# Adding the second aggregate in TensorE's PSUM bank with an identity product, instead of on VectorE

**Profiler page.** One profiled execution on the slowest core, in us unless ns is written; L12 is line 12 of the kernel. 1 busy time (PEld: TensorE's weight loads), 2 busy tenths in 40 slices (PEclk: granted clock), 3 DMA queues, 4 the chain that ended last, 5 costly groups with the idle time before them and its releaser, 6 DMA issues.

```text
span 2513.5 us, 50839 instructions
## 1 busy us (share of the span) xinstructions
PE 2347.6 (93%) x13720; PEld 2027.7 (81%) x13720; DVE 2045.1 (81%) x5816; ACT 1142.3 (45%) x2664; POOL 1265.3 (50%) x999
## 2 busy tenths in 40 slices
PE   5999989999999799999999999899988888988896
PEld 4888778888888688888888888798888888888885
DVE  4877768777777777777777777699999999999998
ACT  3333333333333222222222222377777777777775
POOL 3224554444444233333333333367777777777777
PEclk9999999999999899999999999999999999999998
DMA  9996776676433233333333343467666666666673
GB/s 348 403 403 165 218 190 210 216 245 214 99 84 74 69 84 88 90 88 84 83 84 85 84 136 83 121 205 240 234 234 234 234 234 234 234 240 233 234 248 115
DMA packets 178173, 452.67 MB, mean 180 GB/s; under 512 B 23850, under 2 KB 82762, under 8 KB 178054
## 3 DMA queue, kind: packets, MB, share of 16 engines
q1 hardware_dynamic: 134470, 396.21, 45.4%
q0 software_dynamic: 40864, 52.68, 11.8%
q10 hardware_dynamic: 2720, 2.62, 0.3%
HBM read 259.02 MB, written 192.42 MB: 180 GB/s over the span
## 4 chain that ended last, share of the span: by engine, by line
PE 58%; DVE 20%; issue 16%; POOL 3%; DMA 1%; DVEq 1%; ACT 0%; SPq 0%; POOLq 0%; ACTq 0%
PE psM L620 51%; DVE dst_row L1119 6%; DVE cst L1140 5%; DVE dst_row L1111 4%; PE psT L569 2%; PE psT L594 2%; DVE cmv L1151 2%; POOL agg L487 2%; PE psS L583 1%; PE psS L581 1%; DVE cnr L1134 1%; DVE loB L878 1%; DVE cnr L1125 1%; POOL cr L473 1%; DVE loA L878 1%
## 5 line engine op out<-in xcount | busy, mean ns | idle before, releaser
L981 DVE SCALAR_TENSOR_TENSOR xg<-psM,cw,xg 128x256 f32<-128x256 f32 x1568 | 684.3, 478 | 355.9 <-PE psM L620 353.1
L620 PE MATMUL psM<-basis_hi,hiA 128*128 128x512 f32 x1960 | 796.3, 406 | 22.9 <-DVE loA L878 22.9
L620 PE MATMUL psM<-basis_hi,loA 128*128 128x512 f32 x1960 | 778.8, 397 | 0.0
L620 PE MATMUL psM<-basis_lo,hiA 128*128 128x512 f32 x1960 | 775.9, 396 | 0.0
L487 POOL DMA_INDIRECT agg<-magg,sidx x156 | 248.4, 1592 | 717.4 <-ACT magg L767 478.2
L620 PEld LDWEIGHTS psM<-basis_hi,hiA 128*128 128x128 f32 x1960 | 370.7, 189 | 93.8 <-issue 27.5
L620 PEld LDWEIGHTS psM<-basis_hi,loA 128*128 128x128 f32 x1960 | 370.8, 189 | 89.2
L620 PEld LDWEIGHTS psM<-basis_lo,hiA 128*128 128x128 f32 x1960 | 372.6, 190 | 67.7
L542 POOL TENSOR_TENSOR dst_row<-dst_row,g_bc 128x512 f32<-128x512 f32 x196 | 251.0, 1281 | 222.8 <-ACT dst_row L856 220.0
L736 ACT ACTIVATE xg<-psM,cw 128x256 f32<-128x256 f32 x392 | 164.7, 471 | 370.4 <-DVE xg L1091 225.3
L689 PE MATMUL psM<-loop_hi,hiB 128*128 128x256 f32 x784 | 236.1, 301 | 73.4 <-issue 73.3
(11 more groups left out here) (99 smaller groups left out, 4313.5 us busy)
## 6 DMA issues: line engine op xcount, KB each, us to landing
xg<-in_x_dram SPq DMA_DIRECT2D x196, 512.0 KB, 5.1
agg<-agg_init SPq DMA_DIRECT2D x194, 512.0 KB
basis_raw<-agg SPq DMA_DIRECT2D x98, 512.0 KB, 6.5
dst_row<-agg SPq DMA_DIRECT2D x98, 512.0 KB, 3.5
out_dram<-xg SPq DMA_DIRECT2D x97, 512.0 KB, 4.2
pre_e<-xg SPq DMA_DIRECT2D x98, 128.0 KB, 4.0
xg<-pre_e SPq DMA_DIRECT2D x98, 128.0 KB, 2.9
dst_row<-in_dst_dram SPq DMA_DIRECT2D x10, 625.0 KB, 12.0
```

The source lines that it names most:

```text
L620: last = pe.matmul(psM[b][:], h[:, k % 2, kh * P:(kh + 1) * P], w[:, kh, b * W2:(b + 1) * W2], start=(n == 0), stop=(n == 3 * KH - 1))
L981: dve.scalar_tensor_tensor(out=acc[:, s, j], in0=psM[b][:, j * D:(j + 1) * D], scalar=cw[:, s, n + 2:n + 3], in1=acc[:, s, j], op0=ALU.mul ...
```

**Starting point.**

- time, median of 3 (lowest to highest): 2517.03 us (2516.32 to 2517.33)
- the profiled execution's own time: 2515.62 us
- its span, first to last instruction: 2513.5 us
- mean granted TensorE clock: 0.989
- TensorE busy in the span: 2347.6 us (93%)
- VectorE busy: 2045.1 us (81%)
- GpSimd busy: 1265.3 us (50%)
- ScalarE busy: 1142.3 us (45%)

**Reference program.**

```python
h = relu(layernorm(x)); h_init = h
def layer(h, basis, comp, loop_w, bias):
    msg = sum_b comp[etypes][:, b] * (h[src] @ basis[b])          # 10 bases
    agg = segment_sum(msg * enorm, dst, N)
    return agg + bias + h @ loop_w
h = relu(layer(h, basis1, comp1, loop_w1, bias1))
h = relu(layer(h, basis2, comp2, loop_w2, bias2))
h = h + h_init
out = x + layernorm(h) * ln_g + ln_b
```

**Change tried.** TensorE ends each second product with one more product, the identity (128x128, fp32) as the stationary operand and the 512 columns of agg2's tile as the moving one, which accumulates into psK. VectorE clamps psK and adds h0 in one instruction. The semaphore `c_t2` goes: the bank psK is handed back by `c_v`, and a2's buffer by `c_m2`.

```diff
 # loads (SyncE)
-                        after(sp, c_t2, 2 * (g - AS) + 2)
+                        after(sp, c_m2, 2 * (g - AS) + 2)
                         load_a2(g, k % AS)
 # TensorE, step q
-                        after(pe, c_t2, q - 1)
+                        after(pe, c_v, q - 1)
...
-                                                     stop=(j == 1 and nh == KH - 1 and h is loB), skip_group_check=True)
-                        last.then_inc(c_m2, 1)
+                                                     stop=False, skip_group_check=True)
+                        if k % 2 == 0:
+                            pe.wait_ge(c_a2[k // 2 % AS], 16 * (TA // 8 * it + k // 8 + 1))
+                        pe.matmul(psK[s][:], ident[:], a2[:, k // 2 % AS, half(k)], start=False, stop=True,
+                                  skip_group_check=True).then_inc(c_m2, 1)
 # VectorE, step q
-                        if j % 2 == 0:
-                            dve.wait_ge(c_a2[j // 2 % AS], 16 * (TA // 8 * it + j // 8 + 1))
+                        dve.wait_ge(c_h0, q)
                         after(dve, c_y, q - 4)
                         dve.wait_ge(c_m2, q)
-                        dve.tensor_tensor(v[:, j % 4], psK[j % 2][:], a2[:, j // 2 % AS, half(j)], ALU.add
-                                          ).then_inc(c_t2, 1)
+                        dve.scalar_tensor_tensor(out=v[:, j % 4], in0=psK[j % 2][:], scalar=0.0, in1=h0[:, j % HD],
+                                                 op0=ALU.max, op1=ALU.add).then_inc(c_v, 1)
...
-                    if ran(q - 1, NQ):
-                        dve.wait_ge(c_h0, q)
-                        dve.wait_ge(c_t2, q)
-                        dve.scalar_tensor_tensor(out=v[:, j % 4], in0=v[:, j % 4], scalar=0.0, in1=h0[:, j % HD],
-                                                 op0=ALU.max, op1=ALU.add).then_inc(c_v, 1)
```

More of the change, by code:

```diff
@@ L220, in rgcn_kernel @@
         c_m2 = sem("c_m2")
-        c_t2 = sem("c_t2")
         c_v = sem("c_v")
```

**Effect.** The edit cost 1.4% of the run time.

| | before | after |
|---|---|---|
| time, median of 4 runs (lowest to highest) | 2517.18 us (2516.32 to 2518.76) | 2552.45 us (2549.39 to 2553.95) |
| the profiled execution: its time, its span | 2515.62 us, 2513.5 us | 2549.39 us, 2546.9 us |
| mean granted TensorE clock | 0.989 | 0.99 |
| TensorE busy | 2347.6 us (93%) | 2470.6 us (97%) |
| VectorE busy | 2045.1 us (81%) | 1876.7 us (74%) |

The ratio is 1.0138 (95% interval 1.012 to 1.0155): 35 us slower. The last row of the table holds nearly all of it: 195 x (4.586 - 4.417) = 33 us, out of 33.4 us by which the spans differ. The node stage starts 1.7 us later and its tail is 1.1 us shorter.

The account below looks back on a forecast made before the run. TensorE was to bound the node stage: its own 3.95 us plus 0.86 us for the product make 4.81 us a step against 4.46, +0.35 us times 196 = +69 us, giving 2586 us, range 2553 to 2612.

Parts of the forecast that it names:

- The engine that bounds the stage: Node stage, 196 steps: TensorE, in order and full without its waits, sets the new step of 4.81 us; VectorE stays below.
- VectorE's relief: Node stage: one of two passes over v goes, VectorE drops from 4.29 to about 3.4 us a step.
- The price of the product: Identity product on TensorE, 128x128 by 512 columns in fp32: 0.72 to 0.96 us a step, likeliest 0.86 us.
- TensorE's own work: TensorE's work in a node-stage step without the new product: 3.95 us, to which the product's 0.86 us is added.
- The step before: Node-stage step of the kernel before: 4.46 us on average, with steps of 3.91 and 4.70 us alternating.
- The break-even: Price of the identity product on TensorE at which the change neither gains nor loses: 0.51 us a product.
- The strongest way to the other side: Identity product in one pass, 0.24 us: TensorE needs 4.19 us, time near 2465 us; chance of faster 0.08.

**Why the prediction was right on the direction and wrong on the size.**

The main cause of the 35 us: the identity product adds 0.86 us to TensorE's own 3.73 us in each of 196 steps, so TensorE alone now sets a step of 4.59 us, where before VectorE had set a mean of 4.42 us. Leaving only the product out of the changed kernel gave a step of 3.77 us and 2391.92 us; half of it gave 4.16 us and 2463.02 us; all of it gives 4.59 us and 2552.45 us.

Point by point:

- **The engine that bounds the stage.** The prediction said that TensorE, full without its waits, would take over from VectorE, and that VectorE's relief would only buy back waits. Right: TensorE has 93% of the chain that ended last, and its step is its own 3.73 us and the product's 0.86 us with nothing between. Relief and product can be told apart with the two kernels that have only one of them. VectorE's relief alone (second pass and agg2 left out) takes the kernel from 2516.57 to 2391.92 us, 125 us less. With the product in place the same relief moves it from 2556.54 to 2552.45 us, 4 us, and the runs of the two kernels overlap. The product costs 160 us after the relief and 40 us without it.
- **The price of the product.** The prediction estimated 0.86 us, within 0.72 to 0.96, from the 0.12 us between products of 256 columns and a count of three or four passes. Right: 0.86 us, and 0.43 us for half the columns. But the range was worked out and the point in it was not: three passes of its 0.24 us are 0.72 us and four are 0.96 us, and nothing in the prediction gives 0.86 us, so the exact hit proves little. At 0.24 us a pass the measured price would be 3.6 passes; if there are four, one takes 0.215 us. The Trainium skill, "FP8 and Floating Point Precision", section "TensorE Precision Notes", says that true FP32 takes four passes through the array; the price in this trace fits that at 0.215 us a pass, but the trace shows two instructions and can't count passes.
- **TensorE's own work: the step that failed.** The prediction took 3.95 us from TensorE's busy time (3.91 us in a short step, 3.96 us in a long one, 3.97 us as the mean) as the work that the product is added to. It is 3.73 us, 0.22 us a step or 43 us of the time too much. With the product left out a step of 3.73 us was measured, and in the changed kernel what is left of the step beside the product is 3.73 us too. The busy time held waits for the low part that VectorE makes: in the short step, which looked full, the second product began 0.53 us after the transposes in front of it, and 0.35 us after them once VectorE was no longer late. A matmul's drawn span (0.28 us) is longer than the distance to the next (0.12 us), so a wait shorter than the overlap leaves no idle time. The order of the work rather than its busy share should have been added up: 24 products 0.12 us apart and 8 transposes, with the 0.35 us that each set of four takes in front of a product that does not wait (0.36 us in the kernel before, where the first set of the short step starts at 2007.75 and its product at 2008.11 us), plus about 0.08 us after each set, where the first product is 0.20 us ahead of the next instead of 0.12. That is 2.88 + 0.70 + 0.16 = 3.74 us.
- **The step before.** It was put at 4.46 us, from 134.5 records in 600 us, and told as a short step of 3.91 and a long one of 4.70 us in turn, whose mean would be only 4.31 us. The rest is nine steps of about 6.5 us, one at each turn of the loop of 16 steps, in which VectorE stalls for some 2.5 us. The 600 us hold eight of the nine, so they overstate the mean: the first and the last of the 196 passes give 4.417 us, and without the nine it is 4.32 us. The nine cost about 9 x 2.2 = 20 us of the time before. They are gone in the changed kernel, whose instruction queue moved 50 packets in place of 96; why they went is likely the shorter program of VectorE, but that is not shown. That took 0.04 us a step, 8 us, off the forecast, in the opposite direction. The two errors leave 69 - 43 + 8 = 34 us, and 35 us was measured; the time fell 0.6 us below the range's low end.
- **The break-even.** The prediction put it at 0.51 us a product; with the right own work and step before it is 4.42 - 3.73 = 0.69 us. The runs bracket it and don't measure it: a product of 0.43 us is faster than the kernel before by 2.1%, one of 0.86 us is slower by 1.4%. The strongest way to the other side rested on a product of one pass, 0.24 us, and did not come about.

Why short and long steps alternated before, so that VectorE needed more than its own work, can be read from its timeline beside GpSimd's (start us, duration us), in the long step of the kernel before:

```profile
2001.88 1.30 POOL L549 TENSOR_TENSOR xg<-dst_row,xg 128x512 f32<-128x512 f32 x1
...
2002.71 1.02 DVE L1119 SCALAR_TENSOR_TENSOR dst_row<-dst_row 128x512 f32<-128x512 f32 x1
...
2003.14 1.74 POOL L537 TENSOR_TENSOR xg<-xg,b_bc 128x512 f32<-128x512 f32 x1
...
2003.83 1.06 DVE L1134 SCALAR_TENSOR_TENSOR cnr<-cmv,cnr 128x2 f32<-128x2 f32 x1
```

VectorE's second pass, with both inputs in SBUF, takes 0.67 us in the short step; here it takes 1.02 us and ends 0.55 us after GpSimd's operation that ran when it started. GpSimd's next one takes 1.74 us in place of 1.30, and an operation of VectorE on 128x2 elements takes 1.06 us in place of 0.15 and ends at 2004.89, when GpSimd's ends (2004.88). They take turns. The Trainium skill, "SBUF — State Buffer", section "🔬 SBUF: two separate sides", describes it as an exclusive lock on a port pair shared by the two engines, taken by VectorE's instructions with two SBUF inputs among others, against a GpSimd operation that reads SBUF; these rows agree. The change took away one such instruction, the second pass, and the mean of the 128x2 operation fell from 604 to 219 ns. But the removal alone doesn't do that: with the product left out as well it was 498 ns, and an addition of VectorE with two SBUF inputs took 1364 ns on average in place of 664, so what counts is when the two engines meet. That part of the mechanism was argued from the traces and not tested by itself, and after the change it no longer costs time, as VectorE has waits to spare.

**What to carry to other kernels.**

Before work is moved onto the engine that will become the bound, find what that engine needs for a step without waits: add up the distances between starts in a stretch where nothing holds it up, and do not take its busy time, which on TensorE hides waits shorter than the overlap of two matmuls. Then the break-even price of the moved work is the present step less that sum, here 0.69 us. An addition through an unsplit fp32 identity product held TensorE for 0.86 us for 512 columns and saved VectorE 0.81 us (passes of 0.65 and 0.85 us became one of 0.69 us), so it pays only where TensorE really waits for longer than that in each step. Relief of the other engine counts for next to nothing once the new bound is set, as the 125 us that became 4 us show. And take the length of a step from the first and last record of the whole stage, and look for rare long steps among the others: two stretches picked by eye missed nine steps of 6.5 us.

**What the runs showed of the hardware.**

- An fp32 product of 128x128 by 512 columns accumulating in PSUM runs as two instructions of 592 ns that together hold TensorE for 0.86 us at the full clock (granted 1.00). With 256 columns they are 379 ns each and hold it for 0.43 us.
- VectorE's clamp-and-add with one input in PSUM took 692 ns on average in the changed kernel and 654 ns in the kernel without the product. The 38 ns go with the gap in front of it. In the kernel with half of the product, after 1700 us, 98 of these passes started after a gap and took 0.69 us each, and the 81 that followed the operation before without one took 0.66 us on average.
- The shared turn of VectorE and GpSimd makes the cost of a tiny operation depend on when it comes: 0.15 us alone, and 1.06 us where it came 0.69 us into a GpSimd operation of 1.74 us.
- At each of the nine turns of a loop of 16 steps VectorE stood idle for 2.5 to 2.7 us in the kernel before, with 96 packets on the instruction queue in the whole run. In the changed kernel, where VectorE's program is shorter, there were 50 packets and its longest wait for that pass between 1800 and 2400 us was 0.9 us. That the one causes the other is an inference.
